# Attention row maxima by blocks of 512 queries, loads spread over steps, product-key chunks as straight code

### What does this kernel compute?

```python
def _L0_attn_b_ref(x, W_dq, W_uq, W_dkv, W_uk, W_uv, W_o):
    ...
    scores = jnp.einsum('bqhd,bkhd->bhqk', Q, K) / math.sqrt(D_K)
    causal = jnp.tril(jnp.ones((Sx, Sx), dtype=bool))
    scores = jnp.where(causal, scores, -jnp.inf)
    attn = jax.nn.softmax(scores, axis=-1)
    out = jnp.einsum('bhqk,bkhd->bqhd', attn, V).reshape(Bx, Sx, N_HEADS * D_K)
    return out @ W_o
...
x = x + _L0_attn_a_ref(_layernorm(x, axis=-1), ...)
x = x + _L0_ffn_ref(_layernorm(x, axis=-1), ...)
x = x + _L0_attn_b_ref(_layernorm(x, axis=-1), ...)
x = x + _L0_ffn_ref(_layernorm(x, axis=-1), ...)
```

### What does the change do?

The chunks of a product-key stage are written out one after the other instead of in a loop, and so are the attention's units. Maxima are made, turned, split and written for one block of 512 queries (`b`) at a time. Two blocks stand ahead of the steps; the other turns are spread over the steps of all units, at first at 1.6 times the ordinary pace, until they are 0.58 unit ahead. ScalarE's part of the split goes to VectorE. Unit 0 is loaded by column quarters, other units one transfer every second step (unit 1 every step). The attention output has two buffers.

```diff
         def rounds(eng, one):
-            one(0, 0)
-            one(1, 1)
-            with eng.Fori(0, (NCH - 4) // 2) as i:
-                for b in range(2):
-                    one(i * 2 + (2 + b), b)
-            one(NCH - 2, 0)
-            one(NCH - 1, 1)
+            for c in range(NCH):
+                one(c, c % 2)
...
+UNIT = sum(STEP * qb + STEP for qb in range(QB))
+LOAD_AT, LOAD_EVERY = 2, 2
+LEAD, CATCH_UP = 0.58, 1.6
...
 def attention_plan():
+    steps = [(n, qb, kt) for n in range(NU) for qb in range(QB) for kt in range(STEP * qb + STEP)]
+    blocks = [(n, qb) for n in range(NU) for qb in range(QB)]
+    pieces = [p for b in blocks for p in block_pieces(*b)]
...
+    AHEAD = 2
+    first, one = last_of[AHEAD - 1] + 1, last_of[0] + 1
+    prologue = (pieces[:one] + [("r", 0)] ...)
+    prologue = prologue + pieces[taken:taken + 3] + [("m", 0)] + pieces[taken + 3:first]
+    k, done, passed = first, sum(map(cost, pieces[:first])) / unit_cost, 0.0
+    for g in range(len(steps)):
+        passed += weight[g] / unit_weight
+        target = min(begin + CATCH_UP * passed, LEAD + passed)
+        here = [("m", b) for b in reduced]
+        front = [("r", b) for b in closed]
+        reduced, closed = closed, []
+        fresh = []
+        while k < len(pieces) and done + cost(pieces[k]) / unit_cost / 2 < target:
+            fresh.append(pieces[k])
...
+        turns.append(here + fresh[:1] + front + fresh[1:])
...
         def _(sp):
+            def first_load(c):
+                for r, (pq, pk) in enumerate(PAIRS):
+                    for which, tile, part in ((0, q, pq), (1, k, pk)):
+                        src = qk_dram[which, part, 0:GD, c * BLK:(c + 1) * BLK].rearrange("(h d) t -> d h t", d=DK)
+                        sp.dma_start(tile[0][r * DK:(r + 1) * DK, :, c * BLK:(c + 1) * BLK], src).then_inc(first_loaded[c], 16)
...
-            def rows(n, slot):
-                sp.wait_ge(s["m_ready"], ONE + n + 1)
+            def rows(b):
+                sp.wait_ge(s["m_ready"], ONE + b + 1)
                 for a in range(M_ROWS):
-                    sp.dma_start(dst, m_rows[:, a, :]).then_inc(s["m_loaded"], 16)
+                    for h in range(HG):
+                        dst = q[n % SLOTS][KS_ROWS + a:KS_ROWS + a + 1, h, qb * BLK:(qb + 1) * BLK].rearrange("o (x p) -> o x p", p=P)
+                        sp.dma_start(dst, m_rows[h * STEP:(h + 1) * STEP, a, :]).then_inc(s["m_loaded"], 16)
...
-            for n in range(2):
-                load(n, n)
-            rows(0, 0)
-            units(sp, unit)
+            first_load(0)
+            first_load(1)
+            sp.dma_start(v[0][:].rearrange("p t h c -> p (t h c)"), v_dram[0, :, :]).then_inc(first_loaded[0], 16)
+            for turn in prologue:
+                if turn[0] == "m":
+                    rows(turn[1])
+            first_load(2)
+            first_load(3)
+            for g in range(NST):
...
+                    if due and m < NU:
+                        above(sp, s["pv_done"], max(g - 1, begin))
+                        load(m, i)
...
         def _(pe):
-            pe.wait_ge(loaded[0], ONE + 16 * N_LOADS)
-            for c, piece in enumerate(pieces):
-                take_max(c, c, piece, 0)
-            turn_maxima(FIRST - 1, FIRST - 1, 0)
+            take_turns(prologue)
             pe.wait_ge(s["ones_set"], ONE + SLOTS)
-            units(pe, unit)
+            for g in range(NST):
+                if steps[g][2] == 0:
+                    pe.wait_ge(s["m_loaded"], ONE + (starts.index(g) + 1) * 16 * M_ROWS * HG)
...
         def _(dve):
+            def split_maxima(b):
...
+                above(dve, s["m_loaded"], b * 16 * M_ROWS * HG)
+                nc.vector.tensor_scalar_mul(m_rows[:, 0, :], bank, -1.0).then_inc(s["m_steps"], 1)
```

More of the change, by code:

```diff
@@ L1445, with piece_columns @@
 NEG = -1e30
+UNIT = sum(STEP * qb + STEP for qb in range(QB))
+LOAD_AT, LOAD_EVERY = 2, 2
+RING = 3
+LEAD, CATCH_UP = 0.58, 1.6
+PAIRED, JOINT = False, 2 * P
+def piece_columns(qt, kb):
+    return min(BLK, (qt + 1) * P - kb * BLK)
 def attention_project(nc, sem, xt_dram, qk_dram, v_dram, W_dq, W_dkv, W_uq, W_uk, W_uv):
@@ L1586, in attention_plan @@
 def attention_plan():
[L1590 to L1602, removed]
-            k += 1
-        if i == until:
-            here.append(("m",))
-        turns.append(here)
@@ L1607, in attention_plan @@
[L1607 to L1610, removed]
-def attention_units(nc, sem, qk_dram, v_dram, ao_dram, ident_dram):
[L1618 to L1622, removed]
+    steps = [(n, qb, kt) for n in range(NU) for qb in range(QB) for kt in range(STEP * qb + STEP)]
@@ new lines, in attention_plan, with row_pieces @@
+    weight = [2 * 2 * (BLK - P * max(0, kt - STEP * qb)) + 400 for n, qb, kt in steps]
+    unit_weight = float(sum(weight)) / NU
+    def row_pieces(n, h, qt):
+        qb = qt // STEP
+        kbs, out = list(range(qb + 1)), []
+        while kbs:
+            kb = kbs.pop(0)
+            joint = PAIRED and bool(kbs) and piece_columns(qt, kb + 1) >= JOINT
+            if joint:
+                kbs.pop(0)
+            out.append(("joint" if joint else "max", n, h, qt, kb))
+        return out
@@ new lines, in block_pieces, with cost @@
+    def block_pieces(n, qb):
+        return [p for h in range(HG) for qt in range(STEP * qb, STEP * qb + STEP) for p in row_pieces(n, h, qt)]
+    def cost(piece):
+        kind, n, h, qt, kb = piece
+        return piece_columns(qt, kb) + 120 + (piece_columns(qt, kb + 1) + 120 if kind == "joint" else 0)
+    blocks = [(n, qb) for n in range(NU) for qb in range(QB)]
+    starts = [steps.index((n, qb, 0)) for n, qb in blocks]
+    ends = [s + STEP * qb + STEP - 1 for s, (n, qb) in zip(starts, blocks)]
@@ new lines, in attention_plan @@
+    pieces = [p for b in blocks for p in block_pieces(*b)]
+    unit_cost = float(sum(map(cost, pieces))) / NU
+    last_of = {}
+    for k, (_, n, h, qt, kb) in enumerate(pieces):
+        last_of[n * QB + qt // STEP] = k
+    AHEAD = 2
+    first, one = last_of[AHEAD - 1] + 1, last_of[0] + 1
+    prologue = (pieces[:one] + [("r", 0)] if not PAIRED else pieces[:one + 3] + [("r", 0)] + pieces[one + 3:one + 3])
+    taken = one if not PAIRED else one + 3
+    prologue = prologue + pieces[taken:taken + 3] + [("m", 0)] + pieces[taken + 3:first]
@@ new lines, in attention_plan @@
+    k, done, passed = first, sum(map(cost, pieces[:first])) / unit_cost, 0.0
+    begin, turns, reduced, closed = done, [], [], list(range(1, AHEAD))
+    for g in range(len(steps)):
[7 more added lines that the diff above has]
+            fresh.append(pieces[k])
+            done += cost(pieces[k]) / unit_cost
+            if k in last_of.values():
+                closed.append(pieces[k][1] * QB + pieces[k][3] // STEP)
+            k += 1
+        turns.append(here + fresh[:1] + front + fresh[1:])
@@ new lines, in attention_plan @@
+    assert k == len(pieces) and not closed and not reduced
+    for b, e in enumerate(ends[:-1]):
+        turns[e + 2].append(("o", b))
+    for g, here in enumerate(turns):
+        for turn in here:
+            assert turn[0] != "m" or g + 3 <= starts[turn[1]], (g, turn)
+    return steps, turns, starts, ends, prologue
+def attention_units(nc, sem, qk_dram, v_dram, ao_dram, ident_dram):
+    steps, turns, starts, ends, prologue = attention_plan()
+    NST, SLOTS, ROWS = len(steps), 3, HG * STEP
@@ L1650, in above, with unit_loaded, column @@
         def above(eng, what, value):
-            if not isinstance(value, int) or value > 0:
+            if value > 0:
                 eng.wait_ge(what, ONE + value)
[L1654 to L1660, removed]
+        def unit_loaded(eng, n):
+            eng.wait_ge(loaded[n % SLOTS], ONE + (n // SLOTS + (n % SLOTS != 0)) * 16 * N_LOADS)
+        def column(piece):
+            kind, n, h, qt, kb = piece
+            return (kb + 1) // 2 if PAIRED and qt // STEP >= 2 else kb
         @block.gpsimd
@@ L1718, in _, with load @@
-            rows(0, 0)
-            units(sp, unit)
-            sp.wait_ge(s["ao_stored"], ONE + 16 * NU * QB)
-        def turn_base(n):
-            return n * TURNS + FIRST
+                        src = qk_dram[which, part, 0:GD, c * BLK:(c + 1) * BLK].rearrange("(h d) t -> d h t", d=DK)
+                        sp.dma_start(tile[0][r * DK:(r + 1) * DK, :, c * BLK:(c + 1) * BLK], src).then_inc(first_loaded[c], 16)
+            def load(n, i):
+                slot = n % SLOTS
+                if i < N_LOADS - 1:
+                    r, which = i // 2, i % 2
+                    tile, part = ((q, k)[which], PAIRS[r][which])
+                    src = qk_dram[which, part, n * GD:(n + 1) * GD, :].rearrange("(h d) t -> d h t", d=DK)
+                    sp.dma_start(tile[slot][r * DK:(r + 1) * DK, :, :], src).then_inc(loaded[slot], 16)
+                else:
```

(208 more changed lines are left out.)

91 lines of the change are left out of this document (27 added, 64 removed).

### What does the profiler show before the change?

The page is one execution under the profiler, slowest core; times in us unless marked ns, Lnnn a source line. Parts: engine busy times, 40 slices in busy tenths (PEclk is TensorE's granted clock), DMA queues, the critical chain, the costliest instruction groups (busy, mean ns, idle before and its releaser), DMA issues. The chain is left out here.

```text
span 3765.6 us, 81247 instructions
## 1 busy us (share of the span) xinstructions
PE 3243.5 (86%) x29418; PEld 2264.2 (60%) x29418; DVE 2937.1 (78%) x8854; ACT 1575.8 (42%) x2148; POOL 672.2 (18%) x308
## 2 busy tenths in 40 slices
PE   3997579999999985659999999998379999999997
PEld 2886357778787774513333333433357777777786
DVE  5443699999999995458788888860579999999996
ACT  1221244444444431503666666666144444444441
POOL 0000023333333331020000000000013333333333
PEclk6998699999999997857999999999689999999999
DMA  5525500000000002873311333002800000000000
GB/s 175 193 91 159 178 7 10 19 16 13 19 11 19 10 13 88 255 118 49 51 25 32 52 51 52 6 7 67 266 16 10 10 19 11 19 10 19 15 11 15
DMA packets 206472, 207.43 MB, mean 55 GB/s; under 512 B 48694, under 2 KB 182134, under 8 KB 204662
## 3 DMA queue, kind: packets, MB, share of 16 engines
q1 hardware_dynamic: 206070, 202.04, 21.0%
HBM read 129.18 MB, written 72.42 MB: 54 GB/s over the span
## 5 line engine op out<-in xcount | busy, mean ns | idle before, releaser
L514 PE MATMUL f_p_route<-f_x_w,f_y_hot 128*128 128x64 f16 x8192 | 904.6, 194 | 92.2 <-DVE f_weighted L786 71.0
L527 PE MATMUL f_p_hid<-f_xtc,f_kin_t 128*128 128x256 f16 x6144 | 858.4, 274 | 16.9 <-issue 12.1
L538 PE MATMUL f_p_out<-f_kout,f_hidden 128*128 128x256 f16 x6144 | 855.7, 274 | 16.0 <-POOL f_hidden L441 16.0
L441 POOL TENSOR_TENSOR f_hidden<-f_weighted,f_hidden 128x1024 f16<-128x1024 f32 x256 | 610.0, 2383 | 1308.3 <-DVE f_x_w L776 1302.0
L1874 DVE TENSOR_REDUCE at_part_max<-at_p_ring 128x1 f32<-128x512 f32 (+3 forms) x1280 | 696.8, 603 | 139.5 <-PE at_p_ring L1740 69.4
L514 PEld LDWEIGHTS f_p_route<-f_x_w,f_y_hot 128*128 128x128 f16 x8192 | 694.2, 98 | 143.2 <-issue 117.2
L538 PEld LDWEIGHTS f_p_out<-f_kout,f_hidden 128*128 128x128 f16 x6144 | 602.3, 98 | 194.3 <-issue 119.1
L1857 ACT ACTIVATE at_prob<-at_p_s 128x1024 f32<-128x1024 f32 (+3 forms) x640 | 541.3, 895 | 295.5 <-PE at_p_s L1766 168.1
L527 PEld LDWEIGHTS f_p_hid<-f_xtc,f_kin_t 128*128 128x128 f16 x6144 | 602.2, 98 | 94.4 <-issue 25.0
L631 ACT CAST f_hidden<-f_weighted 128x1024 f16<-128x1024 f32 x256 | 342.9, 1339 | 495.5 <-DVE f_weighted L786 495.5
L626 ACT ACTIVATE f_hidden<-f_p_hid 128x512 f32<-128x512 f32 x512 | 302.7, 595 | 517.0 <-PE f_p_hid L527 516.3
(11 more groups left out here) (251 smaller groups left out, 3165.7 us busy)
## 6 DMA issues: line engine op xcount, KB each, us to landing
at_q<-qk SPq DMA_DIRECT2D x48, 256.0 KB, 15.3
at_k<-qk SPq DMA_DIRECT2D x48, 256.0 KB, 17.2
f_ln_xin<-x SPq DMA_DIRECT2D x16, 512.0 KB, 6.6
xt<-f_ln_xt SPq DMA_DIRECT2D x32, 256.0 KB, 5.1
f_kin_t<-kin_t SPq DMA_DIRECT2D x8, 1024.0 KB, 7.9
f_kout<-kout_parts SPq DMA_DIRECT2D x8, 1024.0 KB, 6.9
f_xt_in<-xt SPq DMA_DIRECT2D x32, 256.0 KB, 3.0
f_xres<-x SPq DMA_DIRECT2D x32, 256.0 KB, 2.7
```

Source lines behind the costliest of these rows:

```text
L441: nc.gpsimd.tensor_tensor(lo, weighted[s % WR], hi, ALU.subtract).then_inc(lo_ready, 1)
L514: last = nc.tensor.matmul(p_route[:, t, :], y_hot[:, s % HR, t // PAIR, :, t % PAIR], x_w[:, s % HR, half, t // PAIR, :, t % PAIR], start= ...
L527: last = nc.tensor.matmul(p_hid[g % 2][:, xp % 2, :], kin_t[:, a, dh, xp * P:(xp + 1) * P], xt[slot][:, b, dh, :], start=i % 6 == 0, stop= ...
L538: last = nc.tensor.matmul(p_out[:, u, :], parts[slot][:, xp, u * P:(u + 1) * P, a], kout[:, b, xp, :], start=g == 0 and i == 0, stop=xp == ...
```

### How long did it take before?

| what | value |
|---|---|
| median of 3 runs | 3775.61 us |
| profiled execution, its own time | 3767.38 us |
| its span in the trace | 3765.6 us |
| TensorE (PE) busy | 3243.5 us, 86% |
| VectorE (DVE) busy | 2937.1 us, 78% |
| ScalarE (ACT) busy | 1575.8 us, 42% |
| GpSimd (POOL) busy | 672.2 us, 18% |
| mean granted TensorE clock | 0.933 |

### What was predicted before the run?

VectorE was taken to limit the attention's opening and product-key stages, TensorE the later attention, VectorE during catch-up. Terms 17 + 20 + 8 - 5 + 31 gave 71 us less: 3704 us, 8 times in 10 between 3660 and 3742.

### Did it help?

The kernel now needs 1.6% less time.

The changed kernel takes 3712.94 us (median of 4 runs, 3711.17 to 3714.12), beside 3775.10 us for the kernel before in the same comparison. The ratio is 0.9836, with a 95% interval of 0.9822 to 0.9851: about 62 us less. The two profiled executions differ by 54.0 us, since the profiled one of before lies 8 us under its median. The kernel before had a median of 3775.1 us beside the changed kernel and of 3768.5 and 3771.2 us beside the kernels of the experiments, so a difference between two kernels that were not measured side by side carries some 7 us; lengths of stretches in the traces are compared with each other.

A forecast was written before the change was run, and what follows sets the result against it.

The forecast's parts named there:

- Product-key loop, 31 us: Product-key stages: TensorE pauses at five loop returns, 9.8 + 5.9 us in one stage; straight code in two stages saves 31 us.
- Opening 58 us less, units 41 us more: Attention: 48 short turns kept in the opening save 58 us; moved maxima cost 21 us, VectorE's limit 20 us; net 17 less.
- 5 us for the extra splits: Attention: twenty-four more transposes and splits of maxima were to cost 5 us.
- the danger of the small lots: Attention rows in 32 small lots: if each landed 4.8 us late, 31 more waits would add 149 us, about 3853 us.
- 20 us for the catch-up: Attention, for half a unit: maxima at 1.6 times the pace make VectorE the limit, an estimated 20 us more.
- Loads, 20 us: Attention start: TensorE's 41.2 us wait for unit 0's load shrinks by 20 us, with under a third of the bytes.
- First rows and the attention's own loop, 8 us: Attention: the 4.8 us wait for the first maxima rows and the loop's return go, 8 us less together.

### Why was the prediction right?

The main causes of the 62 us are two. TensorE's pause at each return of the product-key loop went: with straight product-key code as the only change, the kernel took 31.6 us less (3736.9 against 3768.5 us). And the attention starts sooner: in the profiled executions, the wait for its first load is 14.3 us shorter, and the stretch in which only maxima are made is 67.5 us shorter, of which the later units take back 53.1 us. With all of unit 0's maxima ahead again, the kernel took 3735.8 us instead of 3712.9 us.

The forecast was 71 us less; term by term:

- **Product-key loop, 31 us.** The forecast took TensorE's pauses at five returns in one stage, 15.7 us, twice. Measured 30.2 us in the traces (13.6 and 16.6 us). The mechanism holds too: with three rounds of four chunks, four returns in two stages instead of ten, 8.3 us of the price were left; with six rounds of two, 33.3 us. The Trainium skill's page "Runtime: NRT & Kernel Launch", section "Instruction fetch mechanics", says that a taken branch to code outside the two pages at hand stalls the engine until the target is fetched. The pauses of 3.2 us at a return agree with it: the profile calls them "issue", around the second stage 90 transfers of 16 KB of instructions were made with only the loop put back, and 79 in straight code, and each pause of over 0.8 us ended 1.2 to 1.7 us after such a transfer. No run changed the fetch alone.
- **Opening 58 us less, units 41 us more, and 5 us for the extra splits.** The forecast left 48 of 160 turns of maxima ahead and priced the rest at 29 us a unit under products, with 20 us on top for the catch-up. Measured 67.5 us less and 53.1 us more: a net gain of 14.4 us where these terms had 12. The 29 us a unit for maxima under products held at the end: unit 7, with 0.42 unit of them, grew by 13.4 us, where 0.42 x 29 = 12 us.
- **The step that was mis-sized: the extra transposes and splits at 5 us.** As built they cost at least 21 us: with two buffers for the split rows the kernel took 3691.4 instead of 3712.9 us, and units 1 to 6 took 109.7 instead of 113.8 us each (112.2 us in the kernel before, so the work of the splits itself was cheap). The dear part was the one buffer, which held VectorE until twelve small transfers had been issued, at 0.6 us each, and had landed, once a unit, and TensorE behind it. The forecast had looked for the danger of the small lots at the other end, in score products that wait for late rows, and had priced it at 149 us; that wait stayed at 4.9 us in total.
- **The step of the right size whose reason is not shown: 20 us for the catch-up, because VectorE is the limit.** Unit 0 took 141.1 us, about 19 us over the 79 + 1.31 x 33 = 122 us that 1.31 units of maxima would cost by the other units (79 us without them, 112 with one unit of them). TensorE's waits in it sum to 11.6 us, by reductions (5.2), rows (3.3), keys (1.7) and a split (1.4), and the first 9.5 us of it are at half clock, which costs about 5 us. By these numbers reductions and the split, VectorE's part, are about a third of the 19 us. With half of each reduction left out, VectorE was busy 41 us less in unit 0, and it took 142.1 us; but TensorE then waited 7.6 us longer on transfers and had half clock for 14 us more, so that run does not decide it.
- **Loads, 20 us.** The forecast went by bytes, under a third of those before. Measured 14.3 us. TensorE still waits 26.9 us: 9.6 us until the first transfer is issued, 11.3 us while the 24 transfers of the quarters are issued at 0.47 us each, and 6.1 us for the last one, issued behind them. The number of transfers, which the forecast did not count, sets the middle part.
- **First rows and the attention's own loop, 8 us.** No run changed them alone. The 4.8 us of the first rows went, but other waits for rows came, so that their total barely moved (4.9 against 5.1 us). At the return of the attention's loop TensorE of the kernel before waited 3.3 us on "issue", and unit 2, which holds it, took 115.8 us where the other full units took 110.6 to 112.3 us; the changed kernel has no such wait.

The mechanisms of the large terms held, but that the forecast came within 9 us of the time is in part luck. The opening gave 9.5 us more than forecast and the units took back 7 us more than the 46 us with the splits, so these errors nearly cancel. By the profiled executions the gain is 54 us, 17 us short of 71: the loads 5.7 us, the maxima with the rows and the attention's loop 5.6 us, the product-key loop 0.8 us, and 4.9 us in the rest of the kernel, which were not traced. The medians, in which the kernel before lies 8 us above its profiled execution, make 9 us of the 17.

The parts did not add up when they were measured one by one: 31.6 us for the straight code and 14.2 us for the attention make 46 us. Of the 16 us that are missing, 6.6 us lie in the kernel before, which took 3768.5 us beside these two and 3775.1 us beside the changed kernel. By the profiled executions 9 us of the gap lie in the attention stage, which took 973.4 us beside the loop and 964.2 us without it, with the same code. The trace has TensorE at half clock for 37.5 us in the units of the one and 13.7 us in the other (the start of unit 0 left out), which prices the difference at about 12 us. Why the clock fell more often there is not settled.

### What carries over to other kernels?

The hardware loop of this kernel cost 2 to 3.3 us at each return: count returns and price one from the trace before writing the code out or lengthening the body. Work for a later stage that stands alone at the start is best cut to what the first step needs, and the rest laid under the engine that is busy anyway. When one large hand-over becomes many small ones, look at the buffer that they pass through: it is held for at least as long as the small transfers take to be issued. For a load that the first step waits for, count its transfers and not only its bytes.

### What did the runs show of the hardware?

- Waits of TensorE of no more than 2.2 us were followed by half clock in four of the seven places of the changed kernel: over 1846 to 1850 us, just behind one of them, the granted clock is 0.62, and units 1 to 6 of the kernel with two buffers, which have no such wait, ran at 1.00 (its unit 7 had 3.4 us at half clock 2 us behind a wait of 1.6 us for rows). Which of the places were followed by half clock differed between profiles of kernels with the same attention code.

```profile
1846.00:1850.00 4.00, 4.00 (x30) 2.10 (x29) 2.61 (x6) 1.20 (x3) 0.00 (x0) 0.62 0.01 2
```

- Issuing one of the small row transfers took the queue 0.57 us (median of 384), though it moves 1 KB; in the kernel before, one of 16 KB took 0.59 us (median of 24).
- With the product-key loop, TensorE's pauses on "issue" of over 0.8 us (15 in two stages, both in the kernel before and with only the attention changed) each ended 1.2 to 1.7 us after a 16 KB transfer on the instruction queue; straight code has no such pause in these stages.
